# Who multiplies by the scales: VectorE or GpSimd, in the dequantisation of 4-bit weights

**Trace summary.** One profiled execution on the slowest core, in us unless ns is written; L12 is line 12 of the kernel. 1 busy time (PEld: TensorE's weight loads), 2 busy tenths in 40 slices (PEclk: granted clock), 3 DMA queues, 4 the chain that ended last, 5 costly groups with the idle time before them and its releaser, 6 DMA issues.

```text
span 2903.9 us, 45463 instructions
## 1 busy us (share of the span) xinstructions
PE 2824.3 (97%) x19848; PEld 1958.7 (67%) x19848; DVE 2015.6 (69%) x2767; ACT 1282.6 (44%) x1306; POOL 291.2 (10%) x297
## 2 busy tenths in 40 slices
PE   7999999899889999999999999999999999999998
PEld 5666666566556787446898544898744589854477
DVE  7577787888789686887987698888689794221102
ACT  6333344784684453455454536626355542011100
POOL 1000000335335400000000000000000000000000
PEclk9999999999999999999999999999999999999999
DMA  5666666645545524323352433243424234222222
GB/s 198 198 237 228 253 249 222 246 157 198 195 157 205 210 95 187 132 111 112 135 190 112 181 126 127 102 170 135 194 87 155 109 123 165 84 107 111 93 115 99
DMA packets 83112, 458.05 MB, mean 158 GB/s; under 512 B 6881, under 2 KB 29665, under 8 KB 57057
## 3 DMA queue, kind: packets, MB, share of 16 engines
q1 hardware_dynamic: 66016, 393.27, 37.2%
q0 software_dynamic: 16896, 61.87, 5.5%
HBM read 347.11 MB, written 108.00 MB: 157 GB/s over the span
## 4 chain that ended last, share of the span: by engine, by line
PE 87%; DVE 5%; DMA 3%; ACT 3%; issue 2%; POOL 0%; SPq 0%; ACTq 0%; DVEq 0%; POOLq 0%
PE psum L1199 84%; PE psum L1189 2%; DMA rows<-in_wg_a 1%; ACT y_rows L620 1%; DVE search_rows L962 1%; DMA search_rows<-s_dram 1%; DMA wgu_dram<-weights 1%; ACT y_rows L578 1%; DVE weights L839 1%; DVE rows L908 0%; DVE search_rows L1004 0%; DVE rows L900 0%; ACT rows L599 0%; ACT y_rows L572 0%; ACT rows L606 0%
## 5 line engine op out<-in xcount | busy, mean ns | idle before, releaser
L1199 PE MATMUL psum<-weights,transposed 128*128 128x256 f16 (+2 forms) x14592 | 1842.4, 289 | 4.9 <-ACT y_rows L614 4.9
L1199 PEld LDWEIGHTS psum<-weights,transposed 128*128 128x128 f16 (+1 forms) x14592 | 1431.4, 98 | 403.1 <-ACT y_rows L614 5.2
L1199 PE MATMUL psum<-transposed,weights 128*128 128x512 f16 (+1 forms) x4608 | 916.3, 362 | 9.7 <-issue 9.7
L1199 PEld LDWEIGHTS psum<-transposed,weights 128*128 128x128 f16 x4608 | 450.9, 98 | 472.4 <-issue 10.3
L620 ACT ACTIVATE junk<-search_rows,candidates 128x2752 uint8<-128x2752 f32 x192 | 496.0, 2584 | 226.7 <-DVE candidates L972 189.3
L962 DVE TENSOR_SCALAR_CACHE_REDUCE junk<-search_rows,candidates 128x2752 uint8<-128x2752 f32 x186 | 572.2, 3077 | 4.3
L1113 DVE SCALAR_TENSOR_TENSOR y_rows<-psum,hb_scales,y_rows 128x512 f32<-128x512 f32 x88 | 66.0, 750 | 308.6 <-PE psum L1199 308.4
L614 ACT ACTIVATE y_rows<-psum,unscales 128x344 f32<-128x344 f32 x256 | 135.4, 540 | 282.2 <-PE psum L1199 278.9
L508 POOL TENSOR_TENSOR rstd<-mean_var,minus_half 128x1 f32<-128x1 f32 x64 | 35.3, 552 | 1837.2 <-DVE mean_var L811 1837.2
L533 POOL TENSOR_TENSOR y_rows<-y_rows,weights 128x344 f32<-128x344 f32 x128 | 181.1, 1426 | 270.7 <-ACT y_rows L614 244.8
L620 ACT ACTIVATE y_rows<-search_rows,candidates 128x2752 uint8<-128x2752 f32 x64 | 165.4, 2584 | 65.1 <-DVE candidates L972 49.0
(11 more groups left out here) (116 smaller groups left out, 1459.6 us busy)
## 6 DMA issues: line engine op xcount, KB each, us to landing
weights<-wgu_dram SPq DMA_DIRECT2D x44, 2048.0 KB, 7.8
weights<-wda_dram SPq DMA_DIRECT2D x16, 2816.0 KB, 10.8
weights<-wdb_dram SPq DMA_DIRECT2D x16, 2816.0 KB, 9.5
s_dram<-y_rows POOLq DMA_DIRECT2D x32, 688.0 KB, 8.3
search_rows<-s_dram SPq DMA_DIRECT2D x16, 1376.0 KB, 8.2
weights<-s_dram SPq DMA_DIRECT2D x32, 688.0 KB, 4.7
su_dram<-y_rows POOLq DMA_DIRECT2D x32, 688.0 KB, 6.4
rows<-su_dram SPq DMA_DIRECT2D x16, 1376.0 KB, 12.0
```

The costliest lines, as they stand in the source:

```text
L1199: last = nc.tensor.matmul(PS[:, 4 + bank, at:at + width], lhs(hx, hw, kb, m), rhs(hx, hw, kb, m), start=n == 0, stop=n == 3 * blocks - 1)
```

**Old kernel.**

| | us | share of the span |
|---|---|---|
| the profiled execution | 2905.76 | |
| its span | 2903.9 | |
| TensorE busy | 2824.3 | 97% |
| VectorE busy | 2015.6 | 69% |
| ScalarE busy | 1282.6 | 44% |
| GpSimd busy | 291.2 | 10% |

**Computes.**

```python
x = x + layernorm(A(layernorm(x)))      # x: 2048 tokens x 1024, float32
x = x + layernorm(F(layernorm(x)))

def A(x):                               # w_gate, w_up: 2752 x 1024, w_down: 1024 x 2752, float32
    s = silu(x @ w_gate.T)
    s[the 1376 smallest |s| of each row] = 0
    return (s * (x @ w_up.T)) @ w_down.T

def F(x):                               # same sizes, 4-bit weights, two in an int32
    Wg, Wu, Wd = dequantize(each)       # (w - zero) * scale, one zero and scale per 64 inputs
    return (silu(x @ Wg.T) * (x @ Wu.T)) @ Wd.T
```

**Change tried.** GpSimd multiplies each unit by its scales, in place, after VectorE's subtraction. A new semaphore, `w_centred`, passes the unit from VectorE to GpSimd; `w_ready` is now raised by GpSimd. GpSimd's multiplications stand in its order at the units' places, ahead of the store of the activations of that place.

```diff
--- before.py
+++ after.py
@@ -258,6 +258,7 @@
         tp_done, hi_done, lo_done = sems("tp_done", 2), sems("hi_done", 2), sems("lo_done", 2)
         split_hi, split_lo = sem("split_hi"), sem("split_lo")
         unit_full, u_stored, wd_full = sems("unit_full", 3), sems("unit_stored", 2), sems("wd_full", 2)
+        w_centred = sem("w_centred")
         w_ready, u_hi, u_lo = sem("w_ready"), sem("unit_hi"), sem("unit_lo")
         wd_hi, wd_lo, wd_stored = sem("wd_hi"), sem("wd_lo"), sem("wd_stored")
         mm_done, bank_free = sems("mm_done", BT), sems("bank_free", BT)
@@ -522,8 +523,27 @@
             pool.wait_ge(unit_bounded, 1)
             nc.gpsimd.partition_all_reduce(gmx[:, S_G:N_SCALES], mx[:, S_G:N_SCALES], P, RMAX)\
                 .then_inc(global_ready, 1)
-            for k in range(3, 4 * NCH):
-                stage_out(k)
+            def unit_scaled(n):
+                kind, _ = unit_kind(n)
+                _, _, _, _, blocks, width, _ = UNITS[kind]
+                w = raw(1 + n % 2, 2 * blocks * width)
+                if kind < 2:
+                    w = w.rearrange("p (j n) -> p j n", j=2 * blocks)
+                    s = unit_zs(n, 1, width).unsqueeze(1).to_broadcast([P, 2 * blocks, width])
+                else:
+                    w = w.rearrange("p (j e n) -> p j e n", j=blocks, e=2)
+                    s = unit_zs(n, 1, blocks * width).rearrange("p (j n) -> p j n", j=blocks).unsqueeze(2)\
+                        .to_broadcast([P, blocks, 2, width])
+                pool.wait_ge(w_centred, n + 1)
+                nc.gpsimd.tensor_tensor(w, w, s, ALU.mult).then_inc(w_ready, 1)
+
+            stage_out(3)
+            for c in range(1, NCH):
+                for e in range(8):
+                    if (c, e) in UNIT_AT:
+                        unit_scaled(UNIT_AT[c, e])
+                    if e % 2:
+                        stage_out(4 * c + e // 2)
 
             for k in range(4 * NCH):
                 pool.wait_ge(stage_full[k % 2], 16 * (k // 2 + 1))
@@ -884,13 +904,12 @@
                 nc.vector.tensor_scalar(wi[:, :, 0, :], qi, 4, 15, ALU.logical_shift_right, ALU.bitwise_and)
                 then(nc.vector.tensor_scalar(wi[:, :, 1, :], qi, 15, None, ALU.bitwise_and))
                 if kind < 2:
-                    z, s = (unit_zs(n, d, width).unsqueeze(1).to_broadcast([P, 2 * blocks, width]) for d in range(2))
+                    z = unit_zs(n, 0, width).unsqueeze(1).to_broadcast([P, 2 * blocks, width])
                     w4, wi = (a.rearrange("p j e n -> p (j e) n") for a in (w4, wi))
                 else:
-                    z, s = (unit_zs(n, d, blocks * width).rearrange("p (j n) -> p j n", j=blocks).unsqueeze(2)
-                            .to_broadcast([P, blocks, 2, width]) for d in range(2))
-                then(nc.vector.tensor_tensor(w4, wi, z, ALU.subtract))
-                nc.vector.tensor_tensor(w4, w4, s, ALU.mult).then_inc(w_ready, 1)
+                    z = unit_zs(n, 0, blocks * width).rearrange("p (j n) -> p j n", j=blocks).unsqueeze(2)\
+                        .to_broadcast([P, blocks, 2, width])
+                nc.vector.tensor_tensor(w4, wi, z, ALU.subtract).then_inc(w_centred, 1)
 
             def unit_low(n):
                 kind, _ = unit_kind(n)
```

**After the run.** The edit cost 1.3% of the run time.

The changed kernel takes 2946.95 us (median; 2943.38 to 2948.46) where the kernel before took 2908.24 us (median of 4): 38.7 us more, a ratio of 1.0126 with a 95% interval of 1.0111 to 1.0142. The prediction was 2,916 us, between 2,903 and 2,932.

A forecast was written before the change was run, and what follows sets the result against it. TensorE was taken to set the pace in the dequantisation stage, idling only where another engine's chain of waits reaches it. Terms of 5, 1 to 3 and 1 us were summed to +8 us: 2,916 us, between 2,903 and 2,932.

The forecast's parts named there:

- About 5 us more for the store at the crowded place: Where three units follow within 14 us, the unit store goes out 4 to 8 us later; 5 us counted.
- That still fits the usual 14 us between units.: Dequantisation stage: GpSimd's multiplication, 5.5 to 8.5 us or 7.5 to 11.7 us, fits the usual spacing of units.
- Another 1 us for the activation stores: On GpSimd's queue, activation stores are issued behind its multiplications; 1 us more.
- The chain of the last unit: 1 to 3 us: Last unit feeds the store ahead of the down-weight loads; TensorE's 12.1 us wait, about 3 us slack: 1 to 3 us.
- Almost nothing back from VectorE's freed time: Dequantisation stage: 28 multiplications, 48.1 + 21.6 us, leave VectorE; TensorE waits for none directly, so almost no gain.
- The rival, that freed VectorE time and spread loads dissolve the waits,: Wait at 254 us and part of the down-weight wait dissolve, giving 2,899 us; chance of faster 0.14.

**Why the prediction was wrong.**

The direction was right, and the later message was named as the mechanism; its reach was not seen, and the second main part, the late activation stores, was put at 1 us. Forecast: 8 us slower, 2,916 us, at most 2,932; measured: 38.7 us slower. GpSimd's multiplication itself is not the miss: forecast at 5.5 to 8.5 us for a gate or up unit and 7.5 to 11.7 us for a down unit, it took 5.36 and 6.90 on average.

**The main cause, as measured.** GpSimd's multiplication (5.36 and 6.90 us a unit on average, where VectorE took 2.29 and 3.09) stands in front of two things: the message on which the sync engine loads the next unit and then stores the last one, and the activation stores that GpSimd itself issues. Ahead of these stores GpSimd now also waits for VectorE to have subtracted the unit's zeros. Both kinds of transfer go out later: the message by some 3 to 4 us, the activation stores 8.4 us on average after the last of their activations instead of 0.3. ScalarE, which works strictly in order and also empties TensorE's banks, then waits for stores: for unit stores 83.2 us instead of 31.6, for activation stores 25.4 us instead of none. TensorE stood idle in the stage (70 to 600 us) for 50.8 us instead of 16.2. With the multiplication left on VectorE and the message passed on by GpSimd, 1.1 or 1.3 us later and with the activation stores 5.4 us late on average, the kernel already lost 24.3 us. With the sync engine alone made late, by some 3 us of extra tiny loads, it lost 13.0 us; with the activation stores alone put back, by 5.9 us on average, 17.6 us; with VectorE locked out by scrap multiplications on GpSimd and nearly all activation stores on time, 8.5 us. That these come close to 38.7 us in sum shows nothing, since all of them use up the same slack. No run puts the activation stores ahead of the multiplications in the changed kernel, so their share of its 38.7 us is not measured.

**About 5 us more for the store at the crowded place.** Where three units follow each other within 14 us, a unit store that goes out later holds ScalarE, and through it TensorE, longer. The mechanism was right, and so was the estimate that four PSUM banks hide some 10 us of it (ScalarE's wait of 23.90 us became 12.97 on TensorE). It was mis-sized: the store went out 21.4 us after the sum that TensorE forms early in each chunk instead of 12.3, so 9.1 us later, and TensorE's wait there grew from 4.89 to 12.97 us. 5.2 us of it is the message itself (8.35 instead of 3.12 us after the subtraction). The other 4 us had been gathered earlier: ScalarE came to this place late already, held up by the unit store before (12.0 us instead of 2.4).

**"That still fits the usual 14 us between units."** This step failed, and most of the error lies here: the longer multiplication was taken to cost nothing away from the crowded place. It compared GpSimd's duration with the distance between units, where the transfer behind it had to be counted: from the issue of a store behind the loads of a down unit to ScalarE's next use of its buffer it was 22 to 25 us in the kernel before and 25 to 30 in the changed one, and each of the two buffers is wanted again after some 28 us. ScalarE's 31.6 us of waiting for unit stores in the kernel before showed that this slack was spent. Its long waits behind such a store, one in each of six chunks, grew everywhere and not at the crowded place alone: 12.0, 23.9, 9.3, 7.9, 10.2 and 19.9 us, where it had been 2.4, 15.8, 1.4, 0.1, 3.5 and 8.5. So the delay reached TensorE at places that were free before: 9.48 us near 500 us, 3.51 us near 477 us, and for the weight chunks 6.83 + 2.75 us instead of 2.55.

**Another 1 us for the activation stores.** Mis-sized: put back alone, with the multiplication left on VectorE, they cost 17.6 us. It counted GpSimd's work ahead of a store but not its wait for VectorE's unit, and that wait made up most of the 5.9 us by which those stores were late (the writes that stood for work took 1.4 or 1.9).

**The chain of the last unit: 1 to 3 us.** The number was about right, in part by luck: the first wait for the down weights' sum of squares was 8.7 us and became 11.2. The 12.1 us that the prediction named was the longest of four such waits, a later one that hardly moved (12.2 us); a summary that gives the longest must be opened before a chain is hung on it.

**Almost nothing back from VectorE's freed time.** Right, for a reason that was not seen: VectorE hardly got the time, so whether anybody needed it was not put to the test. 75.2 us of multiplications left it and its busy time fell by 6.4 us, because its other instructions waited for GpSimd's. The Trainium skill describes such a block in "SBUF — State Buffer", section "Who interferes with whom": VectorE and GpSimd share a port pair, and where a VectorE instruction needs it (in a two-port mode, or with two SBUF inputs beside a GpSimd instruction that reads SBUF), whoever issues first holds it for the whole instruction while the other blocks. The trace agrees: the extraction of 128x1024 went from 0.69 to 1.82 us on average, up to 6.45 us.

**The rival, that freed VectorE time and spread loads dissolve the waits,** did not come about: none of TensorE's three kinds of waits in the stage became shorter.

**What to carry to other kernels.**

Before work moves to an idle engine, list what that engine's semaphores release and what its own queue issues behind the work: a later message costs the slack of the transfer behind it, and the waits for that transfer in the trace of before tell whether any slack is left. Count the new engine's wait for its input too, since what it issues next waits behind that as well. Between VectorE and GpSimd, moved work can be exchanged rather than made parallel: here 75.2 us left VectorE and it was busy for only 6.4 us less. And a stand-in for a delay has to be measured in its own trace: tiny writes meant to take 3 to 7 us took 1 to 2. Turning the order on a queue is no free cure: with the stores first the old kernel lost 19.3 us, because then its loads were late.

**What the runs showed of the hardware.**

Where VectorE's instruction is blocked, it is blocked until GpSimd's multiplication ends, even if it is tiny; but not every instruction is blocked. In the changed kernel's timeline:

```profile
113.28 6.12 POOL L538 TENSOR_TENSOR rows<-rows,search_rows 128x2816 f32<-128x2816 f32 x1 [22.14 <-DVE rows L912]
113.31 6.13 DVE L879 TENSOR_SCALAR global_bounds<-global_bounds 128x3 int32<-128x3 int32 x1
...
281.58 6.58 POOL L538 TENSOR_TENSOR rows<-rows,search_rows 128x2048 f32<-128x2048 f32 x1 [18.73 <-DVE rows L912]
...
283.86 1.62 DVE L904 TENSOR_SCALAR rows<-search_rows 128x1408 int32<-128x1408 int32 x1
...
507.50 4.51 POOL L538 TENSOR_TENSOR rows<-rows,search_rows 128x2048 f32<-128x2048 f32 x1 [19.24 <-DVE rows L912]
...
523.25 2.35 DVE L919 SCALAR_TENSOR_TENSOR weights<-rows,scales,weights 128x2048 f16<-128x2048 f32 x1
523.43 8.17 POOL L538 TENSOR_TENSOR rows<-rows,search_rows 128x2816 f32<-128x2816 f32 x1 [10.68 <-DVE rows L912]
...
525.71 6.45 DVE L904 TENSOR_SCALAR rows<-search_rows 128x1024 int32<-128x1024 int32 x1
```

An instruction on three columns, 0.17 us in the kernel before, took 6.13 us, until GpSimd's multiplication had ended. At 523 us VectorE came first: GpSimd's 6.12 us became 8.17, about the 2.17 us that VectorE's instruction still ran. Then VectorE's next one, 0.69 us alone, ended 0.56 us after GpSimd's. Other instructions ran on beside GpSimd's multiplications: the extraction of 1,408 columns took 1.62 us as in the kernel before (283.86 above), and four instructions on one column, from 237.05 to 237.78 us, took 0.15 to 0.17 us each in the middle of the multiplication that began at 234.69. The extraction that is blocked is the faster kind, 0.69 us for 1,024 columns alone. VectorE's counting instruction of 128x2752 with a reduced result took 3.08 us with and without GpSimd's multiplications of the next stage beside it. GpSimd's tiny writes of one column, 33 to 64 in a row, can block too: the instruction on three columns took 1.18 and 1.86 us instead of 0.17 beside them, while the low halves of 2,048 columns kept their 2.35 us.

Where nothing blocked it, GpSimd's multiplication of 2,048 columns took 4.51 us against VectorE's 2.29. "GPSIMD Engine Reference" of the Trainium skill, section "Performance versus the Vector engine", gives a ratio of 1.96 for an addition of this size; the trace agrees (4.51 / 2.29 = 1.97).
